# A decoder layer on eight cores: fillers, order of the key turns, low parts and the order of the Wo stage changed together

### Which function is being tuned?

```python
def _act_quant(x):
    scale = QB / jnp.clip(jnp.max(jnp.abs(x), axis=-1, keepdims=True), 1e-05, None)
    return jnp.clip(jnp.round(x * scale), -QB - 1, QB) / scale
def _weight_quant(w):
    scale = 1.0 / jnp.clip(jnp.mean(jnp.abs(w)), 1e-05, None)
    return jnp.clip(jnp.round(w * scale), -1.0, 1.0) / scale
def _bitlinear(x, w):
    return jnp.einsum('...i,oi->...o', _act_quant(x), _weight_quant(w))
# first attention: 32 heads, 8 key heads, head size 32
q, k, v = (_bitlinear(_layernorm(x, ln_w, ln_b), W) for W in (Wq, Wk, Wv))
q, k = _rope(q), _rope(k)
attn = softmax(q @ k.T / sqrt(32));  x = x + _bitlinear(attn @ v, Wo)
# second attention, keys and values from 64 context rows, same head counts
x = x + softmax(mask(zq @ ck.T / sqrt(32))) @ cv @ w_out.T      # z = layernorm(x)
# experts
logits = z @ route_w.T;  gate = one_hot(argmax(logits)) * max(logits)
x = x + sum over e of gate_e * (z @ A_e.T) @ Bw_e.T
```

### What does the change do?

- Projection: the two angle tables are loaded in the kernel's own order. The sum of the last chunk of Wq is split between ScalarE and VectorE. TensorE adds up Wq's partial sums as they come, with 5 fillers ahead of the last two. The turns of the keys of tiles 0 and 1 stand between VectorE's clips of Wq's units. VectorE makes two of the four additions of the query turns, GpSimd two. The 24 fillers at the end become 16, 16 and 12, behind three different waits.
- Steps: one filler in each of the first 8 steps; then one or two fillers of 380 columns in each step, none while the context is projected. GpSimd makes all low parts of the first four pairs. Wo's total is one product with 8 columns and a reduction on VectorE.
- Wo stage: the head maximum is taken in three parts. The two products of tile 0 stand together, the transposes of z of tile 0 ahead of the last product, and two groups of fillers are gone. ScalarE makes 14 of the 18 context copies before it lays out the first tile.
- Unit loop: the transposes of the attention output come one unit earlier, between the two halves of the output projection, and the statistics of the second norm one unit later than before. The last expert products are interleaved with the transposes.

```diff
--- before.py
+++ after.py
@@ -110,11 +110,11 @@
-WARM_KEYS, WARM_QUERIES, WARM_OUT, WARM_NORM, WARM_QUERY = 20, 8, 10, 4, 5
-WARM_PROJECT = 24
+WARM_TOTAL, WARM_QUERIES, WARM_OUT = 5, 8, 10
+WARM_PROJECT = (16, 12)
 WARM_EXPERT = (10, 5)
 SUMS_ACT = KC // 2
-HEAD_FILLS = (0, 4, 2, 2)
+HEAD_FILLS = (0, 4, 3, 4)
@@ -291,6 +292,19 @@
                     mm = pe.matmul(psW[:, use:use + 1], ones[:], src, start=(i == 0), stop=(i == len(chunks) - 1))
+                mm.then_inc(totalled, 1)
+
+            def total_q():
+                pe.wait_ge(scaled[WK], 1)
+                num = SUMS_ACT + 2
+                for i in range(num):
+                    if i < SUMS_ACT + 1:
+                        pe.wait_ge(summed_q, i + 1)
+                    else:
+                        pe.wait_ge(summed_last, 1)
+                    mm = pe.matmul(psW[:, TOTAL_Q:TOTAL_Q + 1], ones[:], wpart[:, i:i + 1], start=(i == 0), stop=(i == num - 1))
+                    if i == SUMS_ACT - 1:
+                        keep_warm(pe, WARM_TOTAL, psX[:, 0:2 * P], ones[:].bitcast(F16)[:, 0:P], ones[:].bitcast(F16))
                 mm.then_inc(totalled, 1)
@@ -316,7 +330,6 @@
                 transpose_act(t)
-            keep_warm(pe, WARM_KEYS, psX[:, 0:2 * P], ones[:].bitcast(F16)[:, 0:P], ones[:].bitcast(F16))
@@ -324,9 +337,7 @@
-            pe.wait_ge(summed_q, SUMS_ACT)
-            pe.wait_ge(summed_last, 1)
-            total(TOTAL_Q, [wpart[:, i:i + 1] for i in range(SUMS_ACT + 1)])
+            total_q()
             pe.wait_ge(lnw_read, 1)
@@ -348,6 +359,7 @@
                     pe.wait_ge(kv_free, 1)
+                    pe.wait_ge(cos_k, 1)
                 for k in (2 * kp, 2 * kp + 1):
@@ -356,8 +368,12 @@
             total(GUESS_O, [wsum_o[:, 0:1]])
+            pe.wait_ge(kv_free, NT)
+            keep_warm(pe, WARM_PROJECT[0], psA[:, 1], Wt[:, 0, 0:P], Wt[:, 0, 0:S])
             pe.wait_ge(cos_done, 1)
-            keep_warm(pe, WARM_PROJECT, psT[0][:], Wt[:, 0, 0:P], Wt[:, 0, 0:S])
+            keep_warm(pe, WARM_PROJECT[0], psT[0][:], Wt[:, 0, 0:P], Wt[:, 0, 0:S])
+            pe.wait_ge(cos_done, HALF_TURNS)
+            keep_warm(pe, WARM_PROJECT[1], psT[0][:], Wt[:, 0, 0:P], Wt[:, 0, 0:S])
@@ -376,7 +392,10 @@
             def values_high(t):
-                act.wait_ge(kv_full, t + 1)
+                if t < len(KEYS_AT):
+                    act.wait_ge(cos_k, t + 1)
+                else:
+                    act.wait_ge(kv_full, t + 1)
                 act.activation(Vs[:, t, :, 0:DH], psA[:, t, KV:2 * KV].rearrange("p (g d) -> p g d", g=G), ACT.Copy,
@@ -413,6 +432,11 @@
+            def sum_last_half():
+                act.wait_ge(raw_q_in[KC - 1], 16)
+                act.wait_ge(summed_q, SUMS_ACT)
+                act.activation(junk[:, 0, 0:S], raw_q[:, KC - 1, S:], ACT.Abs, accum_out=wpart[:, SUMS_ACT:SUMS_ACT + 1]).then_inc(summed_q, 1)
+
             def moments_of(t):
@@ -426,8 +450,8 @@
             moments_of(3)
-            act.dma_start(cs[:], a["cos"].rearrange("(t p) d -> p t d", p=P)).then_inc(angles_in, 16)
-            act.dma_start(sn[:], a["sin"].rearrange("(t p) d -> p t d", p=P)).then_inc(angles_in, 16)
+            act.dma_start(cs[:], a["cos"].rearrange("p (t d) -> p t d", t=NT)).then_inc(angles_in, 16)
+            act.dma_start(sn[:], a["sin"].rearrange("p (t d) -> p t d", t=NT)).then_inc(angles_in, 16)
             act.dma_start(pos_o[:], a["pos_o"]).then_inc(pos_o_in, 16)
@@ -443,18 +467,21 @@
             lay_act(1)
+            sum_last_half()
             act.wait_ge(scaled[WQ], 1)
...
                     lay_act(QT + u - 1)
+                if u == 2:
+                    values_high(0)
                 if u - 1 in LIMITED_ON_ACT:
                     limit_unit(u - 1)
-            for t in range(NT):
+            for t in range(1, NT):
                 values_high(t)
             act.wait_ge(nat_o_in[0], 16)
-            act.wait_ge(summed_q, SUMS_ACT)
+            act.wait_ge(summed_q, SUMS_ACT + 1)
             act.activation(junk[:, 0, :], nat_o[0], ACT.Abs, accum_out=wsum_o[:, 0:1]).then_inc(guessed_o, 1)
@@ -524,13 +551,12 @@
                 turn_keys(t)
+            keys_low()
+            for i in range(QT):
+                turn_queries(i)
             for i in range(HALF_TURNS):
-                if i < HALF_TURNS - 1:
-                    turn_queries(i)
-                if i == 0:
-                    keys_low()
-                if i >= 1 and not low_on_dve(i - 1):
-                    queries_low(i - 1)
+                if not low_on_dve(i):
+                    queries_low(i)
@@ -607,8 +633,14 @@
             def turn_keys(t):
+                if t < len(KEYS_AT):
+                    dve.wait_ge(kv_full, t + 1)
+                else:
+                    dve.wait_ge(v_hi, t + 1)
+                turn(psA[:, t, 0:KV], KV, sx_k[:, t:t + 1], t, 0, t * KV).then_inc(cos_k, 1)
+
+            def values_low(t):
                 dve.wait_ge(v_hi, t + 1)
-                turn(psA[:, t, 0:KV], KV, sx_k[:, t:t + 1], t, 0, t * KV).then_inc(cos_k, 1)
                 dve.scalar_tensor_tensor(Vs[:, t, :, DH + 1:], psA[:, t, KV:2 * KV].rearrange("p (g d) -> p g d", g=G),
@@ -648,25 +680,30 @@
             dve.wait_ge(raw_q_in[KC - 1], 16)
-            dve.tensor_reduce(wpart[:, SUMS_ACT:], raw_q[:, KC - 1, :], AX.X, ALU.add, apply_absolute_value=True).then_inc(summed_last, 1)
+            dve.tensor_reduce(wpart[:, SUMS_ACT + 1:], raw_q[:, KC - 1, 0:S], AX.X, ALU.add, apply_absolute_value=True).then_inc(summed_last, 1)
             scale_of(WQ, TOTAL_Q, D * D)
...
                 clip_unit(u)
-            for t in range(NT):
+                if u in KEYS_AT:
+                    turn_keys(KEYS_AT.index(u))
+                if u == KEYS_AT[-1]:
+                    values_low(0)
+            for t in range(len(KEYS_AT), NT):
                 turn_keys(t)
+            for t in range(1, NT):
+                values_low(t)
+            dve.wait_ge(totalled, GUESS_O + 1)
+            dve.wait_ge(pos_o_in, 16)
+            spacing(dve, ch, step_o[:], pos_o[:], guess[:], psW[:, GUESS_O:GUESS_O + 1], D * P)
             for i in range(HALF_TURNS):
...
                 turn(psQ[i], S, sx_q[:, i % QT:i % QT + 1], i % QT, buf, at.start).then_inc(cos_done, 1)
-                if i == QT:
-                    dve.wait_ge(totalled, GUESS_O + 1)
-                    dve.wait_ge(pos_o_in, 16)
-                    spacing(dve, ch, step_o[:], pos_o[:], guess[:], psW[:, GUESS_O:GUESS_O + 1], D * P)
-                if i == HALF_TURNS - 1:
+                if i >= QT:
                     dve.wait_ge(cos_done, i + 1)
@@ -689,6 +726,13 @@
     return range(before(step), before(step + 1))
+
+
+def fills_at(step):
+
+    if CTX_AT <= step < CTX_AT + CTX_STEPS:
+        return 0
+    return 1 if rows_at(step) else 2
@@ -707,23 +751,26 @@
 LATE_AT = 52
-EARLY_PAIRS = HP - 4
-LOW_ALONE = HP - 3
+EARLY_PAIRS, EARLY_AT = HP - 8, STEPS - 18
+LOW_ALONE, POOL_ALONE = HP - 3, 4
 CTX_OUT, CTX_LOW_AT, CTX_LOW_STEP = CTX_AT + CTX_STEPS + 1, 53, 2
...
 TURN_P, WEIGH, OUT = range(1, 4)
+TURN_ATT = WEIGH
 LAST = UNITS - 1
 SPLIT_AT_UNIT = {0: (2,), 1: (3,), 2: (4,), 3: (5,), 4: (6, 7)}
-LN3_UNIT = GP + OUT
+LN3_UNIT, LN3_STATS = GP + OUT, GP + OUT + 1
 LN3_LOW = LAST + OUT
...
+    if h < POOL_ALONE:
+        return 0
     return 2 if h % 2 == 1 and h < HP * KC // (2 * KC - 2) or h == HP - 4 else 1
@@ -826,8 +874,8 @@
         x_order = [("y", t, n) for t in range(QT) for n in range(2)] + [("ln", 0, n) for n in range(2)]
-        for s in range(UNITS + OUT):
-            x_order += [("att", s - OUT, 0)] * (0 <= s - OUT < UNITS) + [("p", s - TURN_P, 0)] * (0 <= s - TURN_P < UNITS)
+        for s in range(UNITS + TURN_ATT):
+            x_order += [("p", s - TURN_P, 0)] * (0 <= s - TURN_P < UNITS) + [("att", s - TURN_ATT, 0)] * (0 <= s - TURN_ATT < UNITS)
             if s == 0:
@@ -1032,18 +1080,21 @@
                 elif step % PER_G == 0:
+                    pe.wait_ge(zeroed, 1)
                     pe.wait_ge(max_row[g % 2], 16 * PAIRS * ((g + 1) // 2))
...
-            def weigh(h, t):
+            def weigh(h, t, fills=0):
...
                 if t == 0:
-                    pe.wait_ge(lo_dve, h + 1)
+                    if h >= POOL_ALONE:
+                        pe.wait_ge(lo_dve, h - POOL_ALONE + 1)
                     pe.wait_ge(lo_pool, min(h + 1, LOW_ALONE))
                     ring_wait(pe, o_free, h, 2)
+                keep_warm(pe, fills, psO[h % 2][:, NT * (DH + 1):], id16[:], keep["heads"][:, NT * (DH + 1):S])
                 q = slice(t * P, (t + 1) * P)
@@ -1190,19 +1241,18 @@
-            def project_out(u):
+            def project_out(u, n):
...
                 wait_turned(pe, ("att", u, 0))
-                for n in range(2):
-                    bank = claim("out", t, n) if gp == 0 else place["out", t, n][2]
-                    terms = []
-                    for k in (2 * gp, 2 * gp + 1):
```

(128 more changed lines are left out.)

1 line of the change is left out of this document (removed).

### Where does the old version spend its time?

One profiled execution on the slowest core, in us unless ns is written; L12 is line 12 of the kernel. 1 busy time (PEld: TensorE's weight loads), 2 busy tenths in 40 slices (PEclk: granted clock), 3 DMA queues, 4 the chain that ended last, 5 costly groups with the idle time before them and its releaser, 6 DMA issues.

```text
span 278.8 us, 5420 instructions; the slowest of 8 cores (273.2 to 278.8 us)
## 1 busy us (share of the span) xinstructions
PE 213.7 (77%) x2126; PEld 138.9 (50%) x2126; DVE 212.5 (76%) x401; ACT 155.9 (56%) x248; POOL 138.4 (50%) x164
## 2 busy tenths in 40 slices
PE   5501239987377768799999975589999999987984
PEld 2101226533133235476776643455789977554651
DVE  0749963599988999887699889978697554683673
ACT  0384563854425899964897695716635745332210
POOL 0002881866700445785487779920288966203030
PEclk9999999999869986775799997589999999999999
DMA  5999998100069722113123228655000000000004
GB/s 141 299 330 284 298 287 312 40 1 0 0 153 286 242 75 79 50 51 135 18 96 117 78 77 254 275 180 201 1 2 2 2 0 2 2 0 0 2 0 152
DMA packets 12380, 31.55 MB, mean 113 GB/s; under 512 B 5186, under 2 KB 5314, under 8 KB 11716
## 3 DMA queue, kind: packets, MB, share of 16 engines
q1 hardware_dynamic: 11008, 31.07, 35.1%
q10 hardware_dynamic: 1348, 0.14, 0.4%
HBM read 30.14 MB, written 1.05 MB: 112 GB/s over the span
## 4 chain that ended last, share of the span: by engine, by line
PE 37%; DVE 25%; ACT 7%; issue 3%; DVEq 0%; ACTq 0%
PE a_psO L1098 8%; DVE a_nm L1588 6%; DVE a_lo L1592 6%; PE a_psM L1098 4%; PE a_psM L1010 3%; PE a_psM L1124 2%; PE a_psS L1037 2%; ACT a_pt L1341 2%; DVE a_raw L1612 2%; PE a_psC L1098 2%; PE a_psC L1065 1%; DVE a_pt L1641 1%; DVE wq_late_lo L1621 1%; PE a_psO L1050 1%; PE a_psS L1109 1%
## 5 line engine op out<-in xcount | busy, mean ns | idle before, releaser
L1516 POOL TENSOR_TENSOR a_lo<-a_pt 128x512 f16<-128x512 f32 x34 | 39.1, 1160 | 35.0 <-ACT a_pt L1341 34.9
L1341 ACT ACTIVATE a_pt<-a_psS 128x512 f32<-128x512 f32 x64 | 36.8, 590 | 15.5 <-PE a_psS L1037 15.3
L1588 DVE TENSOR_REDUCE a_nm<-a_psM 128x1 f16<-128x512 f32 x60 | 39.8, 685 | 6.7 <-PE a_psM L1010 6.3
L1037 PE MATMUL a_psS<-a_st 97*128 97x512 f16 x64 | 28.7, 448 | 6.4 <-ACT a_pt L1341 6.1
L1050 PE MATMUL a_psO<-heads,a_pt 128*128 128x33 f16 x256 | 27.4, 187 | 6.2 <-DVE xt L1600 6.2
L1050 PEld LDWEIGHTS a_psO<-heads,a_pt 128*128 128x128 bf16 x256 | 23.2, 103 | 12.1 <-issue 9.3
L1010 PE MATMUL a_psM<-a_st 96*128 96x512 f16 x60 | 25.8, 442 | 2.0 <-DVE a_nm L1588 2.0
L1051 PE MATMUL a_psO<-heads,a_pt 128*128 128x32 f16 x256 | 26.5, 183 | 0.0
L1052 PE MATMUL a_psO<-heads,a_lo 128*128 128x33 f16 x256 | 26.5, 183 | 0.0
L1592 DVE TENSOR_TENSOR a_lo<-a_pt 128x512 f16<-128x512 f32 x30 | 26.0, 884 | 0.0
L1051 PEld LDWEIGHTS a_psO<-heads,a_pt 128*128 128x128 bf16 x256 | 22.5, 103 | 6.8 <-issue 3.6
(11 more groups left out here) (302 smaller groups left out, 690.4 us busy)
## 6 DMA issues: line engine op xcount, KB each, us to landing
p_raw_q<-wqT SPq DMA_DIRECT2D x8, 512.0 KB, 24.8
a_raw<-woT SPq DMA_DIRECT2D x8, 512.0 KB, 3.4
xt<-x SPq DMA_DIRECT2D x4, 512.0 KB, 8.6
Wo<-wo_nat SPq DMA_DIRECT2D x4, 512.0 KB, 26.2
a_raw<-wq SPq DMA_DIRECT2D x4, 512.0 KB, 7.3
a_pt<-wout SPq DMA_DIRECT2D x4, 512.0 KB, 5.4
a_raw<-wout SPq DMA_DIRECT2D x3, 512.0 KB, 9.6
p_nat_k<-wk_nat SPq DMA_DIRECT2D x1, 1024.0 KB, 13.1
```

What stands on the lines that cost most here:

```text
L1037: pe.matmul(psS[step % 2][:], st[0:97, g % ST_RING, 0, c * P:(c + 1) * P], st[0:97, g % ST_RING, 1 + pr, :], start=True, stop=True).then_i ...
L1341: act.activation(pt[:, h % 3, c, :], psS[step % 2][:], ACT.Exp).then_inc(s_free, 1)
L1516: ins = pool.tensor_tensor(lo[:, h % 3, c, :], pt[:, h % 3, c, :], pt_hi[h % 3][:, c, :], ALU.subtract)
L1588: dve.tensor_reduce(nm[:, g % 2, t, pr:pr + 1], bank_of(w)[0][:], AX.X, ALU.max, negate=True).then_inc(m_free, 1)
```

### How long did it take before?

| | |
|---|---|
| median of 3 runs | 286.74 us (280.78 to 292.33) |
| time of the profiled execution | 280.6 us |
| span of its slowest core (core 3) | 278.8 us |
| spans of the eight cores | 273.2 to 278.8 us |
| mean granted TensorE clock, core 3 | 0.920 |
| PE busy | 213.7 us (77%) |
| DVE busy | 212.5 us (76%) |
| ACT busy | 155.9 us (56%) |
| POOL busy | 138.4 us (50%) |

### Faster or slower?

The edit saved 6.0% of the run time.

The changed kernel takes 264.06 us (median of 4 runs, 263.89 to 265.81), against 284.33 us (280.78 to 292.33) for the kernel before beside it; the ratio of the two is 0.940, with a 95% interval of 0.9325 to 0.9474; it lies nearer to 1 than the medians do, because disturbed runs of the kernel before are left out of it. The profiled execution took 264.12 us; its cores span 259.5 to 262.1 us (before 273.2 to 278.8), and their mean granted clock is 0.980 to 0.993 (before 0.907 to 0.925).

The account below looks back on a forecast made before the run. Bounds: VectorE at the projection's end, half-speed TensorE in the pair loop, TensorE in the unit loop. Terms 2.5 + 5 + 1 + 3.5 + 1.5 = 13.5 us off 280.6 gave 267, stated as 268 us, range 261 to 278.

Parts of the forecast that it names:

- 2.5 us forecast from the order of the key turns: End of projection stage: two key turns move into VectorE's gap, ScalarE takes half the last weight sum; 2.5 us saved.
- two key turns would fill VectorE's idle time in 52 to 60 us: Projection stage: VectorE worked 6.21 of 8 us there and waited for others; two of four key turns move in.
- 5 us forecast from fillers that keep TensorE at 2.4 GHz and from VectorE rid of six low parts: Pair loop, 101 to 140 us: TensorE at full clock, pace passes to VectorE, which loses six first subtractions; 5 us saved.
- 1 us from the last maximum and Wo's total: Steps: the smaller last maximum and the single product for Wo's total give 1 us.
- the fillers are what brings TensorE into the context projection at 2.4 GHz: Pair loop: filling TensorE's gaps before the context projection lets it enter the half-speed stretches at 2.4 GHz.
- The forecast's rows at clock 0.50: Pair loop, 116 to 120 and 128 to 132 us: TensorE busy 3.71 and 4.00 of 4 us, setting the pace.
- 3.5 us forecast from fillers and copies off the path: Wo stage: fillers and copies leave the path, z's transposes start earlier; 4.5 us, of which VectorE's late parts keep one.
- ten context copies ahead of that lay-out: Wo stage: ScalarE makes ten context copies, 0.31 us for such a one, before laying out the queries; they leave the path.
- 1.5 us forecast from the tail: Cross unit loop: TensorE is busy throughout and its work stays, so only the tail gains, 1.5 us.
- The way to slower, about 287 us: Steps: clock falls anyway, fillers queue ahead of real products; 12 us more, less 6 saved elsewhere; slower had chance 0.04.

### Why was the prediction right, and where its steps were not?

The main cause of the gain, 284.3 to 264.1 us (ratio 0.940), is not one part but four stages that each got shorter, and a smaller spread of the cores. In the profiled executions the mean core went from 275.2 to 260.6 us: 5.2 us in the projection stage, 5.0 in the 64 steps, 1.7 in the Wo stage and 2.7 in the unit loop and the end. A further 2.1 us come from the spread, as the slowest core now stands 1.5 us over the mean and stood 3.6 us over it before. (That makes 16.7 us in the profiled executions and not 20, as the one of the kernel before, 280.6 us, was shorter than each of the four runs behind its median.) The parts do not simply add up. The kernel before with the whole new projection stage had that stage 4.9 us shorter and took 282.2 us (ratio 1.010, 0.9889 to 1.0319); the head of the steps, the total of Wo and the head maximum on top brought its mean core to 267.4 us and its time to 275.55 us only, since in each execution one or two cores stood 3 us or more over the rest at a lower clock; in the profiled one, where that core took 272.3 us, it was at 1.2 GHz in the context projection.

The forecast of 268 us took 13.5 us in all off the profiled 280.6 us. Its sum came out near by luck in part: the projection (2.5 forecast, 5.2 measured) and the loop (1.5, 2.7) were too small, the Wo stage (3.5, 1.7) too large, the steps (6, 5.0) near in size but for the most part from another cause, and the spread of the cores (2.1) was in no term.

**Projection, 2.5 us forecast from the order of the key turns.** The stage gave 5.2 us, and the turns hardly any of it. Wq's scale was ready 4.4 us earlier; from there to the end of the stage the kernel took 30.9 us before and 30.2 after, so all the reordering is worth 0.8 us. The failed step is that two key turns would fill VectorE's idle time in 52 to 60 us. From the scale to the end of the stage VectorE was busy for 25.0 us before and for 25.0 us after, by the mean of the cores, and in the stretch that the forecast looked at, counted from the scale, for 6.3 of 8 us before and 6.4 after. The turns went between the clips, and VectorE then waited longer ahead of the next clip (2.75 us on the core shown, before 2.05), where ScalarE waits for TensorE's transposes:

```profile
49.65 1.29 DVE L614 TENSOR_SCALAR p_raw_q<-p_raw_q 128x1024 f32<-128x1024 f32 x2 [2.75 <-ACT p_raw_q L388]
```

TensorE began the query products 10.5 us behind the scale before (46.2 to 56.8 us on the core shown) and 12.1 us behind it after (42.1 to 54.2).

Of the 4.4 us, some 1.7 lie between the start of VectorE's last partial sum and the scale (3.8 us before, 2.1 after): half the sum goes to ScalarE, and TensorE has added up the other parts by then. The rest is an earlier load. VectorE's last partial sum before and after, from the timelines:

```profile
42.87 1.22 DVE L651 TENSOR_REDUCE p_wpart<-p_raw_q 128x1 f32<-128x1024 f32 x1 [3.31 <-DMA p_raw_q<-wqT]
```

```profile
39.97 0.69 DVE L683 TENSOR_REDUCE p_wpart<-p_raw_q 128x1 f32<-128x512 f32 x1
```

Before, it waited 3.31 us for a chunk of Wq; after, for none. With only the two angle tables laid out in 512 bytes a partition instead of four rows of 128, the slowest chunk landed 23.5 to 25.1 us after its issue. With the old tables it took 27.4 to 30.6 us in the one profiled execution and 25.1 to 30.0 in another, of the kernel with step fillers added. That kernel has the same projection stage as the one before, and its stage ended 1.7 us earlier, so the load's share is less sure than its 2.7 us look. The Trainium skill, on the page "DMA: Bandwidth & Descriptors", section "Why small descriptors are slow (HBM only)", says that each packet and each descriptor carries a fixed cost. The landings go the same way: with 1024 packets of 128 bytes, 0.13 MB of 31.6, the slowest chunk, issued some microseconds ahead of the tables, took 2 to 4 us longer by the mean of the cores. By which way they hold it up no run shows.

**Steps, 5 us forecast from fillers that keep TensorE at 2.4 GHz and from VectorE rid of six low parts, and 1 us from the last maximum and Wo's total.** The steps did give 5.0 us, but not for the first reason. With the step fillers taken out of the changed kernel the clock fell to half in several stretches and the steps took 100.0 us against 100.2 with them; the time was 265.2 us against 264.1, with intervals that overlap. With fillers and low parts both undone the steps still took 99.9 us. The failed step is that the fillers are what brings TensorE into the context projection at 2.4 GHz. Without them all eight cores of the profiled execution went through that projection at full clock, as their falls to half lay ahead of it and behind it. What the fillers gave up to the scale of Wo (44.3 us in place of 46.1) they took back by the end of the context projection (34.1 in place of 32.4). Put alone into the kernel before, the same fillers did bring something, 277.8 us (ratio 0.986) with steps of 103.1 us in place of 105.1; on top of the other changes of the steps nothing was left of it.

In these runs a half-speed clock cost time where TensorE set the pace, and nothing elsewhere. The last stretch of the steps, where VectorE is busy nearly throughout (19.8 of 21.5 us without the step fillers), took 21.5 us on all eight cores at a mean clock of 0.60 to 0.76 (without step fillers) and 21.4 to 22.4 us at 0.92 to 1.00 (with them). In the context stretch, where TensorE is busy nearly throughout even at full clock (30.9 of 32.4 us), cores of one execution of one kernel (the one before with the new projection stage, head, total and maxima) took 32.4 us at clock 1.00, 35.2 at 0.90, 36.7 at 0.86 and 41.0 at 0.71. The forecast's rows at clock 0.50 came partly from that stretch (TensorE 4.00 of 4 us in 128 to 132 us, VectorE 3.45) and priced it rightly for that core, the slowest, which took 37.3 us for it. Over the eight cores the stretch took 34.4 us before and 34.1 after, so that little of the mean's 5.0 us lies there; it shows in the slowest core.

What gave the 5.0 us: the head maximum in parts takes 1.8 us off the end of the steps (23.29 to 21.51 us on every core when it was added with the single product for Wo's total; 23.3 to 21.8 with the whole change). So the forecast's 1 us for the two was too small. In the chain before, 1.66 and 0.70 us of maxima stood in the last 10 us of the steps:

```profile
175.78 1.66 DVE a_oam L1740
...
183.87 0.70 DVE a_oam L1750
```

The head of the steps gives 2.0 us: with two and two head fillers and VectorE alone on the row of ones, the changed kernel had steps of 102.2 us and took 266.9 us. Before, the clearing took 1.76 us ahead of the first maxima, after 0.48, and the granted clock was 0.68 in 77 to 84 us on the core shown. Which of the two makes how much of the 2.0 us was not taken apart. These effects and what is left, about 1.2 us, are differences of single profiled executions and need not add up. Undoing the low parts alone cost 2.6 us in the steps and 3.2 us in time, undoing them with the fillers nothing in the profiled execution. Why the old low parts cost only where the fillers stand was not settled; the trace shows only where: 1.2 us lie ahead of Wo's scale and 1.3 in the context stretch, of which five of eight cores then ran a part at half speed (35.7 to 36.7 us), two in the changed kernel (35.4 and 35.5), and none without fillers, in the profiled executions.

**Wo stage, 3.5 us forecast from fillers and copies off the path.** It gave 1.7: counted from the head scale, the queries' first lay-out came 1.6 us earlier on the cores shown, not 4.5. Two steps failed. The first is that ten context copies ahead of that lay-out were counted at their own length. They ran beside 2.9 us of query products; from the first of these products to the lay-out it took 3.1 us with the copies and 2.9 without, so they were worth 0.2 us. The second is that what left the path was counted without asking what stood ready behind it: TensorE's last Wo product took the fillers' place, 1.73 us between the transposes of z and the queries. VectorE's queue behind it (low parts, centring of tile 1, late parts) took 7.3 us before and 7.4 after.

The copies also made a new wait. ScalarE now makes 14 of them ahead of its first layout, and on five of the eight cores that layout had to wait for them, by up to 0.5 us; the first Wo product stood 2.8 us behind the head scale before and 2.5 to 3.0 us after. The core shown, where the copies end and the layout starts:

```profile
169.89 4.60 ACT L1417 ACTIVATE kB_hi<-a_ctx_hi 32x128 f16<-32x128 f16 x14
174.52 1.08 ACT L1427 ACTIVATE a_lo<-a_psS 128x512 f16<-128x512 f32 x2
```

So 0.9 us that the forecast did not mention, and that were won just ahead of it, did not reach the path: GpSimd now waits until VectorE has rounded its tile, and VectorE's two roundings take 0.88 us in place of 1.75. Before and after, from the timelines:

```profile
185.51 1.75 DVE L1758 TENSOR_SCALAR a_pt<-xt,a_osq 128x512 f32<-128x512 f32 x2
```

```profile
172.71 0.88 DVE L1817 TENSOR_SCALAR a_pt<-xt,a_osq 128x512 f32<-128x512 f32 x2
```

No run took any part of the Wo stage alone; this account is read from the two traces.

**Unit loop and end, 1.5 us forecast from the tail.** 2.7 us by the means. From the loop's first maximum to the fillers ahead of the expert rows of tile 1 it took 54.9 us before (core 3) and 52.5 after (core 5), and TensorE was idle for 3.2 us of the one and 0.7 us of the other. Its work stayed the same, and it was busy for 35.00 of 35 us in the loop before and 28.00 of 28 after; what went is idle time behind that stretch. From those fillers to the end it took 14.4 us in both, so the new order of the last expert products gave nothing that shows. Undersized, mechanism as told; no run isolated it.

**The way to slower, about 287 us.** The clock did not fall all the same (mean 0.980 to 0.993), and the 46 fillers of 380 columns kept TensorE busy for 14.0 us, yet the steps took 100.2 us with them and 100.0 without. Its sum also took only 6 us off for the rest, where the forecast's own other terms come to 8.5.

### What carries over to other kernels?

Price a low clock or an idle engine only in the stretch where that engine's work ends the waits; the same half speed cost 8.6 us in one stretch on one core and nothing in the next. Compare two kernels at the same distance from an event, not at the same clock time: an idle gap of VectorE that seemed filled had only moved with the work around it. Before counting a string of operations as saved, look what runs beside it: ten copies of 0.3 to 0.4 us each stood beside 2.9 us of products and were worth 0.2 us. A gain in an early stage shifts everything behind it, and with eight cores the time follows the one core that is caught at half speed in the one saturated stretch, so compare stages over all cores before judging a part by the total. Before counting what leaves the path, look which piece of work is next in line on each engine.

### What did the runs show of the hardware that I had not expected?

In one execution TensorE on core 4 was shown busy for 6.00 of 6 us in three stretches on end, from 122 to 140 us, at a granted clock of 0.50 (1.2 GHz), while core 3 ran the same program, as busy, at 1.00. Core 4's clock fell at 117.6 us, and in the 3.6 us ahead of that TensorE had been busy for 2.21 us. Core 3 had its fall too, but earlier, at 111.4 us, with 2.23 of 3.6 us busy ahead of it, and was back at 2.4 GHz at 118.3 us, before the stretch in which TensorE is busy throughout. So the two differ in when the fall comes. What sets that was not isolated.

VectorE's in-memory scaling takes 0.44 us for 128x512, and about twice that while GpSimd works on the neighbouring tile (two took 0.88 and 1.75 us). A pair of such operations took 1.00 us when GpSimd had at most operations of one column to do, and 3.54 us beside GpSimd's work on w_out, in both kernels. The rows are those of the kernel after:

```profile
181.05 1.00 DVE L1696 TENSOR_SCALAR a_pt<-xt,mv,seed 128x512 f32<-128x512 f32 x2
...
189.40 3.54 DVE L1696 TENSOR_SCALAR a_pt<-xt,mv,seed 128x512 f32<-128x512 f32 x2
```

The Trainium skill, "SBUF — State Buffer", section "Who interferes with whom", says that VectorE and GpSimd share a pair of memory ports which one of them locks for a whole instruction, and that this kind of VectorE operation can need it. The rows agree. Even an operation on 128x8 elements took 1.19 us beside an addition of GpSimd's before, and 0.17 us after, on all eight cores, when it stood ahead of the query turns and GpSimd was idle, waiting for ScalarE.
